# Second attention's weights in pieces, first expert tile's rows inside the shared layer, a shift on ScalarE, sixteen gather slots at the end

## What was changed

- The query weights come as eight DMAs of one eighth each. Four are issued ahead of the gathers of tile 3's rows, after the shared expert's first layer; the other four after the loads issued at tiles 9, 11, 13 and 15. Before, one DMA was issued at tile 6.
- The transposes and copies of tile 0's rows stand after the third quarter of the shared expert's second layer, no longer behind all of it; the wait for the shared expert's additions moves to the first write into the same PSUM.
- In the second attention's end, the shift (minus mean times reciprocal deviation) is made by ScalarE from a negated mean that VectorE writes, no longer by VectorE.
- In the last combine, 16 slots (8 blocks) hold gathered results, before 4 (2 blocks). In both combines one semaphore counts both gathers of a block, and both are awaited ahead of the block's first addition.

```diff
@@ -132,9 +132,9 @@
     ):
         sm[n] = [stack.enter_context(nc.semaphore(f"{n}{i}"))
                  for i in range(3)]
-    for n in ("d_ys", "d_yg"):
+    for n, k in (("d_ys", 4), ("d_yg", 8)):
         sm[n] = [stack.enter_context(nc.semaphore(f"{n}{i}"))
-                 for i in range(4)]
+                 for i in range(k)]
     sm["d_x"] = [stack.enter_context(nc.semaphore(f"d_x{i}"))
                  for i in range(4)]
     sm["d_win"] = [stack.enter_context(nc.semaphore(f"d_win{i}"))
@@ -184,7 +184,8 @@
         "p (a b) -> p a b", b=4)
     Sa = sbuf("Sa", [128, 2, 64], F32)
     Ra = sbuf("Ra", [128, 2, 64], F32)
-    endlog, endrstd, endshift = (Sa[:, 0, ts(i, 16)] for i in range(3))
+    endlog, endrstd, endshift, endneg = (
+        Sa[:, 0, ts(i, 16)] for i in range(4))
     bqk = sbuf("bqk", [128, 9], F32)
     gwt = sbuf("gwt", [128, 2, 16], F32)
     gext = sbuf("gext", [128, 16, 9], BF16)
@@ -283,7 +284,8 @@
     hd = cb(arA, 10240, [2, 4, 256])
     ysb = cf(arA, 16384, [4, 1024])
     yg = [cf(arD, 0, [1024]), cf(arD, 2048, [1024]), cf(arD, 4096, [1024]),
-          cf(arC, 6144, [1024])]
+          cf(arC, 6144, [1024]),
+          *(cf(arA, 2048 * i, [1024]) for i in range(12))]
     xnTf = xnT.ap().rearrange("p a c -> p (a c)")
     w1r = [arC.ap()[:, 0:4096], xnTf[:, 0:4096], xnTf[:, 4096:8192]]
     w2r = [arC.ap()[:, 4096:8192], xnTf[:, 8192:12288], xnTf[:, 12288:16384]]
@@ -441,6 +443,7 @@
         return v[:, :, x0:x0 + n]
 
     FFN_LN = (1, 3)
+    NYG = (2, 8)
     XN_ROWS = (192, 448)
 
 
@@ -527,15 +530,27 @@
         v.bn_aggr(lnmv[:, lt, :],
                   bnst[:, 2 * pa:2 * pa + 2, :].rearrange("p a b -> p (a b)")
                   ).then_inc(sm["ln_aggr"], 1)
+        if st == 3:
+            v.wait_ge(sm["ln_aggr"], g + 1)
+            v.tensor_scalar(endneg[:, lt:lt + 1], lnmv[:, lt, 0:1], -1.0, None,
+                            op0=Alu.mult).then_inc(sm["ln_neg"], 1)
 
     def end_rstd(a, st, q, lt):
         g = (st - 1) * 16 + q
         a.wait_ge(sm["ln_aggr"], g + 1)
         a.activation(endlog[:, lt:lt + 1], lnmv[:, lt, 1:2], AF.Ln,
-                     bias=epsb[:], scale=1.0).then_inc(sm["ln_log"], 1)
+                     bias=eps2b[:] if st == 2 else epsb[:],
+                     scale=1.00001 if st == 2 else 1.0
+                     ).then_inc(sm["ln_log"], 1)
         a.wait_ge(sm["ln_log"], g + 1)
         a.activation(endrstd[:, lt:lt + 1], endlog[:, lt:lt + 1], AF.Exp,
                      scale=-0.5).then_inc(sm["ln_rstd"], 1)
+        if st == 3:
+            a.wait_ge(sm["ln_rstd"], g + 1)
+            a.wait_ge(sm["ln_neg"], 0 + q + 1)
+            a.activation(endshift[:, lt:lt + 1], endrstd[:, lt:lt + 1],
+                         AF.Identity, scale=endneg[:, lt:lt + 1]
+                         ).then_inc(sm["ln_shift"], 1)
 
     def end_shift(v, st, q, lt):
         g = (st - 1) * 16 + q
@@ -762,13 +777,15 @@
                                      bounds_check=lim[1], oob_is_err=False
                                      ).then_inc(sm["d_xs"][k % 3], 16)
 
-        def results(i):
-            lt, c = i // 2, i % 2
-            if i >= 4:
-                e.wait_ge(sm["f_res"], f * 16 + (i - 4) // 2 + 1)
-            e.indirect_dma_start(yg[i % 4], None, YS, at(gidx, 16 * c + lt),
-                                 bounds_check=lim[2], oob_is_err=False
-                                 ).then_inc(sm["d_yg"][i % 4], 16)
+        def results(lt):
+            n = NYG[f]
+            if lt >= n:
+                e.wait_ge(sm["f_res"], f * 16 + lt - n + 1)
+            for c in range(2):
+                e.indirect_dma_start(yg[2 * (lt % n) + c], None, YS,
+                                     at(gidx, 16 * c + lt),
+                                     bounds_check=lim[2], oob_is_err=False
+                                     ).then_inc(sm["d_yg"][lt % n], 16)
 
         lim = [e.to_reg(n) for n in (1023, L - 1, NYS - 1)]
         weights1(0)
@@ -782,6 +799,9 @@
         for k in (1, 2):
             weights1(k)
             weights2(k)
+        if f == 0:
+            for a in range(4):
+                gpsimd_bweights(e, a)
         rows(3)
         for k in range(NTILE):
             if k + 4 < NTILE:
@@ -790,17 +810,16 @@
                 weights1(k + 3)
             if k >= 1 and k + 2 < NTILE:
                 weights2(k + 2)
-            if f == 0 and k == 6:
-                gpsimd_bweights(e)
+            if f == 0 and k in (9, 11, 13, 15):
+                gpsimd_bweights(e, 4 + (k - 9) // 2)
         for i in range(4):
             e.wait_ge(sm["d_ys"][i], ys_loads(f + 1, i) * 16)
-        for i in range(2 * NLT):
-            results(i)
-
-    def gpsimd_bweights(e):
-        e.wait_ge(sm["f_sw2"], 16)
-        e.dma_start(wq, Wqm.rearrange("a p c -> p a c")
-                    ).then_inc(sm["d_wq"], 16)
+        for lt in range(NLT):
+            results(lt)
+
+    def gpsimd_bweights(e, a):
+        e.wait_ge(sm["f_sw1" if a < 4 else "f_sw2"], 16)
+        e.dma_start(wq[:, a, :], Wqm[a]).then_inc(sm["d_wq"], 16)
 
     def gpsimd_attn_b(e):
 
@@ -1120,15 +1139,17 @@
         e.wait_ge(sm["f_gext"], f + 1)
         e.wait_ge(sm["f_xidx"], f + 1)
         e.wait_ge(sm["d_b2"], (f + 1) * 16)
+        e.wait_ge(sm["f_sgelu"], (f + 1) * 16)
         for lc in range(4):
             shared2(lc)
-        e.wait_ge(sm["f_sgelu"], (f + 1) * 16)
-        e.wait_ge(sm["f_sres"], (f + 1) * 16)
-        rows(0)
+            if lc == 2:
+                rows(0)
         for j in range(NTILE):
             if j + 1 < NTILE:
                 rows(j + 1)
             first(j)
+            if j == 1:
+                e.wait_ge(sm["f_sres"], (f + 1) * 16)
             if j >= 1:
                 second(j - 1)
         second(NTILE - 1)
@@ -1169,7 +1190,7 @@
 
         e.wait_ge(sm["f_yev"], 2 * NTILE)
         e.wait_ge(sm["d_wkv"], 32)
-        e.wait_ge(sm["d_wq"], 16)
+        e.wait_ge(sm["d_wq"], 128)
         for o in range(9):
             for k in range(8):
                 w = wq[:, k, ts(o)] if o < 8 else wkk[:, k, :]
@@ -1837,6 +1858,26 @@
         e.tensor_copy(g_extT, psB_bf[0:9, 2048:4096]
                       ).then_inc(sm["f_gext"], 1)
+        def rows(j):
+            for a in range(2):
+                e.wait_ge(sm["f_t"], 2 * (f * NTILE + j) + a + 1)
...
+        def results(j):
...
@@ -1846,28 +1887,8 @@
                     1.0, o, op0=Alu.mult, op1=Alu.add)
             i.then_inc(sm["f_sres"], 1)
-
-        def rows(j):
...
-        def results(j):
...
-        rows(0)
+            if lt == 11:
+                rows(0)
         for j in range(NTILE):
             if j + 1 < NTILE:
                 rows(j + 1)
@@ -1875,15 +1896,19 @@
                 results(j - 1)
         results(NTILE - 1)
 
+    def yg_loads(f, lt):
+
+        return 2 * (lt // 2 + 1) if f == 0 else 2 * (
+            (8 if lt % 8 < 2 else 0) + lt // 8 + 1)
+
     def vector_combine(e, f, lt):
-
+        n = NYG[f]
+        e.wait_ge(sm["d_yg"][lt % n], yg_loads(f, lt) * 16)
         for c in range(2):
-            i = 2 * lt + c
-            e.wait_ge(sm["d_yg"][i % 4], (f * 8 + i // 4 + 1) * 16)
             if c == 1:
                 e.wait_ge(sm["f_first"], f * 16 + lt + 1)
             op = e.scalar_tensor_tensor(
-                stream[:, lt, :], yg[i % 4], gwt[:, c, lt:lt + 1],
+                stream[:, lt, :], yg[2 * (lt % n) + c], gwt[:, c, lt:lt + 1],
                 stream[:, lt, :], op0=Alu.mult, op1=Alu.add)
             op.then_inc(sm["f_first" if c == 0 else "f_res"], 1)
 
@@ -2023,11 +2048,8 @@
             e.scalar_tensor_tensor(stream[:, lt, :], yw, onrm[:, lt, 2:3],
                                    stream[:, lt, :], op0=Alu.mult,
                                    op1=Alu.add).then_inc(sm["b_res"], 1)
-            if lt >= 1:
-                end_shift(e, 3, lt - 1, lt - 1)
             e.wait_ge(sm["b_res"], lt + 1)
             end_stats(e, 3, lt, lt)
-        end_shift(e, 3, NLT - 1, NLT - 1)
 
     with nc.Block() as block:
         block.tensor(tensor_prog)
```

More of the change, by code:

```diff
@@ L120, in build_nc @@
         "f_t", "f_tot", "f_totb", "f_w1", "f_w2", "f_widx", "f_xt", "f_yev",
-        "ln_aggr", "ln_copy", "ln_shift", "ln_log", "ln_norm", "ln_rstd", "ln_stats",
+        "ln_aggr", "ln_copy", "ln_shift", "ln_neg", "ln_log", "ln_norm", "ln_rstd", "ln_stats",
         "ln_trans", "p_center", "p_l0", "p_l1",
@@ L1839, in vector_ffn @@
                       ).then_inc(sm["f_gext"], 1)
[L1840 to L1848, removed]
         def rows(j):
@@ L1868, in results @@
                               ).then_inc(sm["f_yev"], 1)
-        rows(0)
+        for lt in range(NLT):
+            e.wait_ge(sm["f_sw2"], f * 16 + lt + 1)
+            for dc in range(2):
+                o = stream[:, lt, ts(dc, 512)]
+                i = e.scalar_tensor_tensor(
+                    o, psB[:, (lt % 2) * 1024 + dc * 512:
```

(5 more changed lines are left out.)

## The program it belongs to

```python
x = x + attn_a(layernorm(x)) @ w_out.T + b_out
x = x + ffn(layernorm(x))
x = x + attn_b(layernorm(x))        # q = (xn @ Wq), scores, @ Wo, layernorm
x = x + ffn(layernorm(x))

def ffn(x):                          # the same weights both times
    w, idx = top_k(sigmoid(x @ gate_W), 2)      # 8 experts, 2 a row
    w = w / w.sum()
    y = sum(w[i] * (gelu(x @ W1[idx[i]] + b1) @ W2[idx[i]] + b2) for i in (0, 1))
    shared = gelu(x @ Ws1 + bs1) @ Ws2 + bs2
    return y + shared
```

## The kernel as it stood

| what | before |
|---|---|
| time, median of 3 executions | 2026.55 us (2024.59 to 2036.93) |
| the profiled execution's own time | 2020.02 us |
| its span (slowest of 8 cores, 2006.9 to 2018.0) | 2018.0 us |
| mean granted TensorE clock, both dies | 0.887 and 0.886 of full speed |
| TensorE busy | 1578.3 us, 78% |
| VectorE busy | 1263.9 us, 63% |
| ScalarE busy | 1129.3 us, 56% |
| GpSimd busy | 295.0 us, 15% |
| chain that ended last | PE 55%, ACT 16%, issue 13%, DVE 8%, DMA 7% |
| 32 first matmuls of a usual expert tile, in that chain | 3.49 us |
| query weights' load, one DMA of 2048 KB (as stored in SBUF) | 32.1 us from issue to landing |
| one addition of the combine (L1885) | 1282 ns |

### Its profile

How to read it: one execution, slowest core, us unless ns; L and a number is a source line. 1 busy time by engine, 2 the same in 40 slices (tenths; PEclk the granted TensorE clock), 3 DMA queues, 4 the chain that set the end, 5 groups by cost and what they waited for, 6 DMA issues and landing times.

```text
span 2018.0 us, 33895 instructions; the slowest of 8 cores (2006.9 to 2018.0 us)
## 1 busy us (share of the span) xinstructions
PE 1578.3 (78%) x10859; PEld 752.6 (37%) x10859; DVE 1263.9 (63%) x1857; ACT 1129.3 (56%) x1749; POOL 295.0 (15%) x322
## 2 busy tenths in 40 slices
PE   3765888988889996999795578877777769999900
PEld 1332222222222233356473334444444333576600
DVE  1665588888888776544245784778676756444444
ACT  2665699999999857112121125789897771122200
POOL 1000000000000000225341210000000002355233
PEclk9888889988889895999897799789899879999955
DMA  7112543254432803428886434111220124388677
GB/s 169 56 17 30 82 65 53 48 74 64 58 57 45 96 8 119 157 85 250 260 267 204 155 110 85 53 64 64 85 64 22 46 81 154 114 271 269 243 257 263
DMA packets 77003, 235.28 MB, mean 117 GB/s; under 512 B 19357, under 2 KB 23965, under 8 KB 70562
## 3 DMA queue, kind: packets, MB, share of 16 engines
q0 software_dynamic: 39440, 128.00, 28.6%
q1 hardware_dynamic: 35090, 96.73, 13.6%
q10 hardware_dynamic: 2304, 8.39, 1.2%
HBM read 258.33 MB, written 83.96 MB: 170 GB/s over the span
## 4 chain that ended last, share of the span: by engine, by line
PE 55%; ACT 16%; issue 13%; DVE 8%; DMA 7%; POOL 1%; ACTq 0%; SPq 0%; DVEq 0%; POOLq 0%
PE psB L923 8%; PE psA L1072 8%; PE psB L1086 7%; ACT arC L1460 6%; DMA arD<-ys,arC 4%; PE psA L967 4%; ACT arD L1391 3%; PE psB L1045 3%; PE psA L1031 3%; PE psA L1148 3%; PE psB L938 2%; PE psA L871 2%; PE psA L1059 2%; PE psB L967 2%; DMA xnT<-w_b,widx 2%
## 5 line engine op out<-in xcount | busy, mean ns | idle before, releaser
L1426 ACT ACTIVATE arA<-psA,b1all 128x256 bf16<-128x256 f32 x184 | 77.3, 470 | 388.5 <-PE psA L1072 388.5
L1460 ACT ACTIVATE arC<-psA 128x1024 bf16<-128x1024 f32 (+1 forms) x320 | 265.2, 906 | 40.9 <-PE psA L1218 22.9
L923 PE MATMUL psB<-xnT,arC 128*128 128x512 bf16 x768 | 234.0, 398 | 7.3 <-DVE arA L1655 6.3
L1979 DVE TENSOR_TENSOR arD<-arC,arA 128x1024 bf16<-128x1024 bf16 (+1 forms) x320 | 189.6, 609 | 75.3 <-ACT arC L1460 60.4
L1866 DVE COPY arA<-psB 128x1024 f32<-128x1024 f32 x92 | 112.7, 1225 | 194.3 <-PE psB L1086 173.8
L1391 ACT ACTIVATE arD<-psA 128x1024 bf16<-128x1024 f32 x171 | 214.5, 1255 | 31.5 <-PE psA L971 31.4
L1677 DVE TENSOR_REDUCE Sa<-arC 128x1 f32<-128x1024 f32 x128 | 156.0, 1219 | 67.0 <-ACT arC L1397 65.5
L967 PE MATMUL psA<-arA 64*128 64x512 bf16 x342 | 143.7, 421 | 32.2 <-ACT arD L1391 17.8
L1677 DVE TENSOR_REDUCE Sa<-xn_tok 128x1 f32<-128x1024 f32 x128 | 156.0, 1219 | 15.1 <-ACT xn_tok L1397 10.7
L1218 PE MATMUL psA<-arA,arC 64*128 64x512 bf16 (+3 forms) x640 | 122.1, 374 | 37.6 <-ACT arC L1460 32.3
L1232 PE MATMUL psB<-arC,arD 128*128 128x65 bf16 x2176 | 128.0, 200 | 19.4 <-DVE arD L1979 16.7
(11 more groups left out here) (343 smaller groups left out, 2919.3 us busy)
## 6 DMA issues: line engine op xcount, KB each, us to landing
ys<-arA SPq DMA_DIRECT2D x92, 512.0 KB
w_b<-W_t POOLq DMA_DIRECT2D x16, 1024.0 KB, 19.7
stream<-x SPq DMA_DIRECT2D x16, 512.0 KB, 13.7
arA<-tbl SPq DMA_DIRECT2D x8, 1024.0 KB, 5.6
out<-stream ACTq DMA_DIRECT2D x16, 512.0 KB, 3.8
arC<-w_inT_t POOLq DMA_DIRECT2D x24, 256.0 KB, 3.9
xn<-arA SPq DMA_DIRECT2D x24, 256.0 KB, 2.0
arA<-tbl SPq DMA_DIRECT2D x8, 768.0 KB, 4.0
```

The lines of the kernel that those rows point to most:

```text
L923: mm = e.matmul(ps, wring[:, j % 6, kk, :], xnT[:, kk, ts(lsub, 512)], start=(kk == 0), stop=(kk == 7))
L1460: e.activation(ering[:, r % 3, :, a:512], sbank(n)[:, :, a:512], AF.Exp, bias=-CSTAB, scale=0.125).then_inc(sm["b_exp"], 1)
L1979: e.tensor_tensor(pring[:, r % 4, :, a:512], ering[:, r % 3, :, a:512], ebv(g, x0, 512 - a), Alu.mult).then_inc(sm["b_mul"], 1)
```

## Expected

The prediction took no engine to bound the kernel throughout, but four stretches each with its own limit. Terms -16 -5 -11 -12 +3 = -41 us took 2026.5 to 1985.5 us; it predicted 1986 us, range 1970 to 2004.

## On the chip

New time over old: 0.975, so faster.

The changed kernel takes 1976.68 us (median of 4 executions, 1974.76 to 1980.87); the kernel before takes 2025.57 us (median of 4, 2024.01 to 2036.93). The ratio is 0.975, with a 95% interval of 0.9711 to 0.9789: faster. It fell from 2016 us (12 executions of the kernel before, timed beside the runs of the experiments) to 1970.8. In some executions the cores of one die or of both are granted a lower clock and run some per cent longer; medians, ratios and ranges leave these out.

A forecast was written before the change was run, and what follows sets the result against it.

The forecast's parts named there:

- the load of the query weights: Whole 4 MB load sharing GpSimd's queue with the tiles' loads; half moved to a quiet stretch, four pieces between tiles: -16 us.
- the quiet stretch: Place where half of the query weights' load was to move, within the -16 us given for the whole load.
- the gaps between tiles: Place for the other four pieces, where DMA is less than full; within the same -16 us.
- the clock: First matmuls after the wait for loads take 6.27 us instead of the usual 3.49: 2.8 us lost.
- The last combine: Final stretch, DMA 0.81 busy over 93 us; sixteen slots close most gaps, but ramp and last store stay: -12 us.
- The double wait: First layer: both gathers of a block awaited before its first addition; about 1.3 us, twice or thrice: +3 us.
- The shift on ScalarE: End of second attention: local operation of about 0.35 us replaces 1.14 us wait for VectorE; 0.8 us off, fifteen times: -11 us.
- The earlier transposes: First expert matmul starts at about 881.5 instead of 884.16, its rows transposed and copied earlier, in both layers: -5 us.
- The prediction's way to no gain: Late pieces stall four tiles 4 us each, tail memory-bound, double wait 1.3 us in sixteen blocks (+21): about 2031 us.

## Review

### Why the prediction was right

The prediction was 1986 us (1970 to 2004), as a sum of -41 us; measured were 1976.7 against 2025.6 us. By the two traces the span of the median core (the median over the eight cores) fell by 40.6 us. The errors of the five terms, measured less predicted, are -0.5, +0.25, +2.5, -0.9 and -1.1 us: that the sum comes out so close is in part luck. That the times differ by 48.9 us and the spans by 40.6 has two parts. The kernel before took less in its profiled execution than in the timed ones (2020.0 us against 2024.0 to 2036.9), and over the timed executions the median core fell by about 45 us; and the slowest core lay about 9.6 us above the median core before and 5.9 after, which no term foresaw.

**Main cause: the load of the query weights no longer stands as one block before the tiles' loads.** The term was -16 us, measured -16.5 in the first mixture's tiles, some 13 of it idle time of TensorE and 3.4 its busy time, at a granted clock of 0.99 instead of 0.95. The 4 MB load, issued at the sixth tile on GpSimd's queue, made TensorE wait for rows and weights issued behind it. With one DMA put back alone, TensorE again waited 14.03 us for a tile's rows and 1.56 us for weights, the mixture's tiles took 203.1 us instead of 186.15, and the median core lost 14.7 us. Gathers of rows issued behind the load landed after 33.8 us, usually after 6.1, while stores on another queue landed after 10.6 instead of 6.9: it was the place in the queue far more than the full DMA engines. Eight pieces issued back to back lost 15.9 us, as much as one DMA; eight pieces, one at every second tile, lost only 3.0. So it is the spacing, and not the size of the piece. The prediction named the quiet stretch for one half and the gaps between tiles for the other, and priced neither; the quiet stretch is worth about 3 us. Of the wait's cost it put 2.8 us down to the clock, taking the usual 3.49 us from the chain that ended last and 6.27 from the timeline; in the timeline alone the usual value is 3.66, which makes 2.6.

The Trainium skill, page "DMA: Bandwidth & Descriptors", section "Two DMAs through the same engine are not ordered", says that within one queue of one DMA engine descriptors start in order, though they need not finish so; by that rule a gather issued behind the load waits for it, however the load is cut. The 33.8 us of the gathers, and the equal loss with eight pieces back to back, agree.

**The last combine.** The term was -12 us, from DMA being 0.81 busy over the last 93 us; measured -12.9, from the last tile's first product to the end. With sixteen slots instead of four, DMA is 1.01 busy at 334 GB/s in the middle of this stretch, so I expect nothing there from still more slots; no run has more. The Trainium skill, same page, section "Specifications", gives about 358 GB/s as one core's share of HBM. The measured 334 is near it, but no run here shows which limit it is.

**The double wait** was the step that was wrong in place and size, though not in the sum. It is that both gathers of a block are awaited ahead of its first addition. I priced it at 3 us in the first layer, where it cost 1.9, and did not see it in the last combine. There, with four slots and the double wait, the stretch took 123.05 us; with four slots and a wait for each gather 109.5. The 13.5 us come from VectorE and GpSimd taking turns: the first addition starts later, so the slots come free later. The number of slots alone is worth 27.3 us with the double wait; what sixteen slots bring over the old scheme, 12.9 us, is a net. Whether the double wait still costs anything with sixteen slots is open, as no run has them with a wait for each gather.

The slots and the wait belong together because one semaphore counts both gathers. The Trainium skill, same page, section "Why a DMA increments its semaphore by 16 and not by 1", says that with two DMAs in flight on one semaphore a wait for the first one's count can pass before the first has fully landed. So whoever shares one waits for both. The traces show the price of that wait, not the hazard.

**The shift on ScalarE.** The term was -11 us (0.8 us a block, fifteen times, which is 12); measured -8.5. The mechanism was right: ScalarE was packed but for a wait of 1.14 us a block, and with the shift back on VectorE alone the wait returned and the stretch took 93.4 instead of 83.55 us. The size was off in the price of the new operation, taken as 0.35 us: it starts 0.15 us after the last, takes 0.29 us and is followed by another 0.10, together 0.54. A block went from about 6.3 to 5.65 us, 0.65 less and not 0.8.

**The earlier transposes.** The term was -5 us for both layers; measured -1.5 in the first (46.10 to 44.60 us from the start of the shared expert's second layer to the first expert product) and -3.25 in the second (+1.65 where the transposes now stand, -4.9 behind it), together -4.75. They were not undone alone, so this is read from traces, and it scatters: in five further traces with the same transposes the sum lies between -3.8 and -6.9.

The prediction's way to no gain (about 2031 us) needed the late pieces to stall four tiles, the last combine to be bound by memory from the start, and 1.3 us for the double wait in all sixteen blocks of the first combine. None happened: TensorE was busy for 179.15 of 182 us beside the pieces, DMA had a fifth of the last combine to give, and the first combine lost 1.9 us.

### What to carry to other kernels

A long load for later, put on the queue that feeds the present stage, delays what is issued behind it by nearly its whole duration (a gather of rows from 6.1 to 33.8 us beside a load of 32.1); the engine loses less, here 15.6 us, as far as it has tiles in store. Let the stage's own loads come between its pieces; cutting it without that gains nothing. When several transfers share a semaphore, look at when the first consumer now starts and when its buffer comes free: with few buffers the producer and the consumer may fall into taking turns. In a packed in-order engine, a tiny operation made locally (0.54 us with its gaps) can be cheaper than a wait for another engine's (1.14 us).

### What the runs showed of the hardware that was not expected

Where the shared expert's second layer starts, VectorE stood still on some cores for something that the profile cannot place on the core's own engines or queues ("remote"). The changed kernel's core 1, and core 6 of the kernel with the shift on VectorE, where L822 and L812 issue the four early pieces:

```profile
841.76 2.23 POOL L822 DMA_DIRECT2D arB<-Wq_m  x4
846.48 1.21 DVE L1859 COPY arD<-psB 9x2048 bf16<-9x2048 bf16 x1 [16.00 <-remote]
...
848.27 1.86 PE L1064 MATMUL psB<-arB,arA 128*128 128x512 bf16 x4 [14.96 <-DVE arD L1859]
```

```profile
843.28 2.24 POOL L812 DMA_DIRECT2D arB<-Wq_m  x4
853.59 1.21 DVE L1849 COPY arD<-psB 9x2048 bf16<-9x2048 bf16 x1 [21.90 <-remote]
```

TensorE had finished that copy's input at about 833.3 us, so core 1 lost some 13 us (its shared second layer starts at 848.3 us, the median core's at 834.9), and it is the slowest core of that profile. On most cores nothing of the sort happens. I first took the four early pieces for the cause, as they are issued about then, and the counts point that way: in the four traces with early pieces 7 of 32 cores have such a wait of 6.8 us or more. In three without, 2 of 24 do (6.8 and 8.0 us, both with the single load), and none is longer than 3.1 us in the kernel before or with pieces at tiles 1 to 15. But the order in time speaks against it. The two waits above began at about 830.5 and 831.7 us, some 11 us before the pieces were issued (841.76 and 843.28; counted from TensorE's end on core 1 it is still 8 us), and on core 0 of the changed kernel such a wait of 7.84 us ended at 837.50, with its pieces issued at 841.23. So the pieces cannot be what starts these waits; whether they lengthen one, and what the engine waits for, stays open. The four early pieces are worth about 3 us to the median core; the times of the slowest core, 1976.7 and 1980.8 us from separate comparisons with overlapping ratios, don't decide whether they cost it anything.
